# Attention layer over 2,048 nodes: the low part of the softmax weights turned by TensorE instead of by the DMA crossbar

## The edit

The low part `pl` is no longer turned by the crossbar. TensorE turns its 16 blocks of 128 x 128, eight each into banks 4 and 5, read as fp16 (`turn_low`), and ScalarE copies both banks into the buffer that the crossbar used to fill (`low_read`). The high part and the adjacency matrix stay with the crossbar. In the loop, turn_low(t-1) stands between scores(t) and weighted(t-2), and the last one after weighted(T-2), ahead of the second layer's turn16(0). `p_low` waits for TensorE's reads of `pl` instead of for the transfer, weighted(t) waits for both of ScalarE's copies, and turn16(0), which uses bank 4, waits for the last of them.

```diff
--- before.py
+++ after.py
@@ -295,7 +295,7 @@
         adjT_landed = [sem(f"adjT_landed{k}") for k in range(AB)]
         fill_ready, exp_done = sem("fill_ready"), sem("exp_done")
         p_hi, p_lo, sup_hi, sup_lo = sem("p_hi"), sem("p_lo"), sem("sup_hi"), sem("sup_lo")
-        PT_landed = [sem(f"PT_landed{part}") for part in (HI, LO)]
+        PT_landed, lt_mm, lt_read = sem("PT_landed"), sem("lt_mm"), sem("lt_read")
         pv_mm, pv_read, xb_ready, xb_used = sem("pv_mm"), sem("pv_read"), sem("xb_ready"), sem("xb_used")
 
         y_normed = sem("y_normed")
@@ -363,17 +363,16 @@
                 sp.dma_start_transpose(adjT[:, t // TB, :, t % TB * P:(t % TB + 1) * P], adjb[:, t % AB, :]) \
                     .then_inc(adjT_landed[t % AB], 16)
 
-            def turn_p(t, part):
-
-                sp.wait_ge((p_hi, p_lo)[part], 2 * t + 2)
+            def turn_p(t):
+
+                sp.wait_ge(p_hi, 2 * t + 2)
                 wait_from(sp, pv_mm, t - 1)
-                sp.dma_start_transpose(PT(part, t % 2), (ph, pl)[part][:, :]).then_inc(PT_landed[part], 16)
+                sp.dma_start_transpose(PT(HI, t % 2), ph[:, :]).then_inc(PT_landed, 16)
 
             for t in range(AB):
                 turn_adj(t)
             for t in range(T):
-                turn_p(t, HI)
-                turn_p(t, LO)
+                turn_p(t)
                 if t + AB < T:
                     turn_adj(t + AB)
 
@@ -567,12 +566,23 @@
                     if c % 2:
                         ins.then_inc(e_mm, 1)
 
+            def turn_low(t):
+
+                pe.wait_ge(p_lo, 2 * t + 2)
+                wait_from(pe, lt_read, 2 * t)
+                for h in range(2):
+                    for k in range(T // 2):
+                        jt = h * T // 2 + k
+                        ins = nc.tensor.transpose(bank16(4 + h)[:, k * P:(k + 1) * P], pl[:, jt * P:(jt + 1) * P],
+                                                  identb[:, :])
+                    ins.then_inc(lt_mm, 1)
+
             def weighted(t):
 
                 u = t % 2
                 wait_from(pe, pv_read, t - 1)
-                for part in (HI, LO):
-                    pe.wait_ge(PT_landed[part], 16 * (t + 1))
+                pe.wait_ge(PT_landed, 16 * (t + 1))
+                pe.wait_ge(lt_read, 2 * t + 2)
                 for jt in range(T):
                     ins = mm(bank(6 + u), PT(HI, u)[:, jt, :], sup[:, jt, :], start=(jt == 0), stop=False,
                              skip_group_check=True)
@@ -587,8 +597,10 @@
                 group0(n)
             scores(1)
             pe.wait_ge(p0_lo, P0_GROUPS)
+            turn_low(0)
             for t in range(2, T):
                 scores(t)
+                turn_low(t - 1)
                 if t == 2:
                     pe.wait_ge(sup_lo, TB)
                 weighted(t - 2)
@@ -596,6 +608,8 @@
 
                 to = TURN_BANK[g]
                 pe.wait_ge(conv_lo, 2 * g + 2)
+                if g == 0:
+                    pe.wait_ge(lt_read, 2 * T)
                 if g == 2:
                     pe.wait_ge(pv_read, T - 1)
                 if g == 5:
@@ -678,6 +692,7 @@
                         aggregate_tiles(0, 0, f, (jt,))
 
             weighted(T - 2)
+            turn_low(T - 1)
             turn16(0)
             turn16(1)
             project16(0)
@@ -867,8 +882,16 @@
                 run(em[:, t % 2, :], em[:, t % 2, :], ACT.Exp, bias=negm[:, t:t + 1], accum_out=Z[:, t:t + 1]) \
                     .then_inc(exp_done, 1)
 
+            def low_read(t):
+
+                wait_from(act, pv_mm, t - 1)
+                for h in range(2):
+                    act.wait_ge(lt_mm, 2 * t + h + 1)
+                    run(PT(LO, t % 2)[:, h * T // 2:(h + 1) * T // 2, :].rearrange("p a b -> p (a b)"), bank16(4 + h),
+                        ACT.Copy).then_inc(lt_read, 1)
+
             def p_high(t):
-                wait_from(act, PT_landed[HI], 16 * t)
+                wait_from(act, PT_landed, 16 * t)
                 act.wait_ge(exp_done, t + 1)
                 for h in range(2):
                     cols = slice(h * HALF, (h + 1) * HALF)
@@ -905,10 +928,12 @@
             make_fill(2)
             exp_row(1)
             p_high(1)
+            low_read(0)
             make_fill(3)
             for t in range(2, T):
                 exp_row(t)
                 p_high(t)
+                low_read(t - 1)
                 if t + 2 < T:
                     make_fill(t + 2)
                 if t == T - 3:
@@ -916,6 +941,7 @@
                 if t == T - 2:
                     conv_high(range(7, 11))
             conv_high(range(11, 13))
+            low_read(T - 1)
 
             def turned_read(g):
 
@@ -1161,7 +1187,7 @@
                                                accum_out=mx[:, u, h:h + 1]).then_inc(e_read, 1)
 
             def p_low(t, u):
-                wait_from(dve, PT_landed[LO], 16 * t)
+                wait_from(dve, lt_mm, 2 * t)
                 for h in range(2):
                     dve.wait_ge(p_hi, 2 * t + h + 1)
                     cols = slice(h * HALF, (h + 1) * HALF)
```

## What the kernel has to compute

```python
def _L0_gnn_ref(x, adj, weight, bias, node_w, edge_w):
    node_att = softmax(x @ node_w, axis=0)
    h = x @ edge_w                        # 2048 x 256
    e = h @ h.T                           # 2048 x 2048 scores
    e = where(adj > 0, e, -9e15)
    edge_att = softmax(e, axis=1)
    combined_att = node_att * edge_att
    support = x @ weight
    return adj * combined_att @ support + bias

x = _layernorm(x + _L0_gnn_ref(x, adj, ...))
x = _layernorm(x + _L1_gnn_ref(x, adj, adj, ...))   # reads the same adjacency matrix
x = _layernorm(x + _L2_gnn_ref(x, adj, ...))
x = _layernorm(x + _L3_gnn_ref(x, adj, ...))
```

## Where the time went without the edit

| | |
|---|---|
| median of three runs | 824.06 us (818.98 to 829.39) |
| profiled execution, its own time | 820.74 us |
| span of the profiled execution | 818.6 us |
| TensorE (PE) busy | 772.6 us, 94% |
| weight loads (PEld) busy | 507.8 us, 62% |
| VectorE (DVE) busy | 444.4 us, 54% |
| ScalarE (ACT) busy | 335.5 us, 41% |
| transfers issued by SyncE (queue q1) | 33.44 MB, 20.9% of the 16 engines' span |
| granted TensorE clock | 0.993 of full speed |

### Its profile

How to read it: one execution, slowest core, us unless ns; L and a number is a source line. 1 busy time by engine, 2 the same in 40 slices (tenths; PEclk the granted TensorE clock), 3 DMA queues, 4 the chain that set the end, 5 groups by cost and what they waited for, 6 DMA issues and landing times.

```text
span 818.6 us, 11896 instructions
## 1 busy us (share of the span) xinstructions
PE 772.6 (94%) x4288; PEld 507.8 (62%) x4288; DVE 444.4 (54%) x929; ACT 335.5 (41%) x504; POOL 99.8 (12%) x201
## 2 busy tenths in 40 slices
PE   7898988999999999999979999999989999997997
PEld 6776755666678878787835645675664556464443
DVE  4486675578859788888853373221235111113655
ACT  4675445557376464646531234232244322223100
POOL 1012111111220010101011130000002000000443
PEclk9999999999999999999999999999999999999999
DMA  8979999995500000000020000000000000000011
GB/s 226 186 129 177 179 179 170 186 184 105 109 1 14 1 1 2 1 1 1 1 83 1 0 1 0 1 0 0 0 10 17 1 1 0 0 0 1 19 40 45
DMA packets 112572, 42.41 MB, mean 52 GB/s; under 512 B 103313, under 2 KB 109585, under 8 KB 112529
## 3 DMA queue, kind: packets, MB, share of 16 engines
q1 hardware_dynamic: 110224, 33.44, 20.9%
q0 software_dynamic: 2304, 8.39, 6.6%
HBM read 22.95 MB, written 2.10 MB: 31 GB/s over the span
## 4 chain that ended last, share of the span: by engine, by line
issue 40%; PE 39%; DVE 5%; DMA 5%; SPq 4%; ACT 4%; POOL 3%; POOLq 0%; ACTq 0%; DVEq 0%
PE ps L654 11%; PE ps L829 7%; PE ps L779 6%; SPq L370 4%; DMA turned<-pl 4%; PE ps L565 3%; PE ps L577 3%; PE ps L766 3%; PE ps L524 2%; PE ps L579 1%; PE ps L547 1%; ACT em L867 1%; POOL rstd L422 1%; DVE em L1159 1%; ACT ph L875 1%
## 5 line engine op out<-in xcount | busy, mean ns | idle before, releaser
L654 PE MATMUL ps<-adjT,x 128*128 128x512 bf16 (+1 forms) x768 | 174.6, 379 | 6.4 <-DVE x L1399 3.8
L654 PEld LDWEIGHTS ps<-adjT,x 128*128 128x128 f16 x768 | 71.7, 98 | 90.0 <-issue 5.8
L577 PE MATMUL ps<-sup,turned 128*128 128x512 f16 x256 | 85.7, 384 | 7.1 <-DMA turned<-pl 6.4
L1117 DVE TENSOR_TENSOR hh_lo<-hf,hh_hi 128x512 fp32r<-128x512 f32 x32 | 22.1, 692 | 116.6 <-ACT hf L1063 116.6
L801 PE MATMUL ps<-adjT,G 128*128 x384 | 83.6, 379 | 0.4 <-ACT hf L1063 0.4
L703 PE MATMUL ps<-H_hi,es_hi 128*128 128x258 f32 x256 | 76.7, 300 | 2.2 <-DVE es_lo L1117 1.7
L703 PE MATMUL ps<-H_hi,es_lo 128*128 128x258 f32 x256 | 72.4, 283 | 0.0
L703 PE MATMUL ps<-H_lo,es_hi 128*128 128x258 f32 x256 | 72.3, 283 | 0.0
L579 PE MATMUL ps<-sup,turned 128*128 128x256 f16 x256 | 70.6, 276 | 0.0
L801 PEld LDWEIGHTS ps<-adjT,G 128*128 128x128 f16 x384 | 37.3, 98 | 45.4 <-issue 0.9
L1168 DVE SCALAR_TENSOR_TENSOR pl<-em,ph 128x1024 f16<-128x1024 f32 x32 | 41.0, 1322 | 39.2 <-DMA turned<-pl 31.5
(11 more groups left out here) (197 smaller groups left out, 1416.4 us busy)
## 6 DMA issues: line engine op xcount, KB each, us to landing
adjb<-in_adj POOLq DMA_DIRECT2D x16, 512.0 KB, 7.3
x<-in_x SPq DMA_DIRECT2D x4, 512.0 KB, 6.0
out<-adjf SPq DMA_DIRECT2D x16, 128.0 KB, 1.7
adjf<-in_L_gnn_W SPq DMA_DIRECT2D x1, 1024.0 KB, 6.1
W1f<-in_L_gnn_W SPq DMA_DIRECT2D x1, 512.0 KB, 3.9
adjf<-in_L_gnn_W SPq DMA_DIRECT2D x1, 512.0 KB, 3.9
we<-in_L_gnn_edge_w SPq DMA_DIRECT2D x1, 256.0 KB, 3.8
w0x<-in_L_gnn_weight SPq DMA_DIRECT2D x1, 256.0 KB, 7.1
```

Of the source, the lines that this page charges most:

```text
L577: ins = mm(bank(6 + u), PT(HI, u)[:, jt, :], sup[:, jt, :], start=(jt == 0), stop=False, skip_group_check=True)
L654: ins = mm(bank(4 + f), x16[:, part, jt, f * P:(f + 1) * P], adj(b, jt), start=(jt == 0 and part == HI), stop=(jt == T - 1 and part == LO))
```

## Expected

Transfers pace early rounds, TensorE later ones; with the change TensorE paces all at 11.6 us. Start and rounds about 4.3 us late by the fourteenth weighted tile, plus end 2.5, make 6.8; 824.06 + 6.8 is about 830 us, range 821 to 839.

## Timing with the edit

The kernel now needs 1.5% more time.

The changed kernel takes 835.21 us (median of ten runs, 833.48 to 838.04), the kernel before 822.88 us beside it on the same chip (818.98 to 837.38). The ratio is 1.0153 with a 95% interval of 1.0120 to 1.0185: 12.3 us slower. The profiled executions, 820.74 and 835.24 us, lie 14.5 us apart, since that of before is one of its quicker ones. Nearly all of their difference (818.6 to 833.1 us of span) arises before 236 us; what follows is the same work 14 us later.

What follows compares the result with a forecast made beforehand.

Steps and rivals of the forecast that it cites:

- the rounds: First layer's loop: every round 10.7 + 0.92 = 11.6 us; 0.2 us less in eight rounds, 0.9 more in four.
- the start: Loop's start: turn of tile 1 waits for the low part until 60.7; second weighted tile at 73.2, 2.6 us later.
- the end: Loop's end: last turn unhidden, 0.46 us to the first bank, then two ScalarE copies of 1.0 us: about 2.5 us.
- the 11.8 us that the prediction gave each of eight early rounds: Kernel before, second to tenth weighted tile: transfers set the pace, 94.55/8 = 11.8 us a round.
- some 7 in the prediction: Loop rounds: VectorE and ScalarE have room, some 7 us from a score's end to the low part, against over 11.
- The strongest way to slower: Fifteen rounds: unhidden weight loads, or turns held by ScalarE copies and single low buffer, 1.5 us each, 853 us; slower 0.07.

## Looking back

### Why the prediction was right, and by the wrong amounts

The forecast was 830 us (821 to 839), 6 us slower than before, within 2%. Measured were 835.2 us, 12.3 us slower by the medians: the direction and the range held, the size was about half of the true one. The range held by its width: of the three terms the rounds were sized well, the start and the end at half or less of what they cost.

**The main cause.** The loss lies in the tiles at the two ends of the loop, and not in turning the low part by TensorE as such. At the start TensorE has to turn tile 1 before it may do the first weighted tile, stands idle until then and goes on at half clock; at the end it waits for ScalarE's copies of the turned low part. With the low part of tiles 0, 1 and 15 given back to the crossbar and TensorE turning the other thirteen (and the copy of tile 14 moved ahead of the last exponential), the kernel took 825.75 us, 0.9996 of the kernel before (0.9967 to 1.0024), against 1.0153 for the change. In the change's own trace TensorE's three large waits in this layer are there: 5.2 us ahead of the turn of tile 1 (all but 0.4 of it for the low part itself), and, for ScalarE's copies, 1.8 us ahead of weighted tile 14 and 1.7 us ahead of the second layer's first turn.

**The rounds: the sum right, one reading not.** The prediction took 11.6 us for a round, TensorE's own 10.7 and 0.92 for the transposes, and said that the crossbar would bind no more. The trace has 11.60 us and 0.91. TensorE's idle time between 76 and 200 us fell from 6.6 to 0.4 us, and the twelve rounds from the second to the fourteenth weighted tile cost 2.3 us more than before (1.7 forecast; one round took 12.2 us). But the 11.8 us that the prediction gave each of eight early rounds of the kernel before, paced by transfers, is an average that no round had. In its trace the first four took 10.7 to 10.9 us, TensorE's own pace, and the next four 13.1, 13.9, 12.4 and 12.3. In the first of these four TensorE waited 2.1 us for VectorE's maximum and for no transfer (VectorE itself had waited 3.1 us for one); behind the 3.0 us wait for a transfer in the second the granted clock fell to 0.50. So the change costs 0.7 to 0.9 us in each of eight rounds and gives back 4.7 us in four; the sum came out because it started from the total. From a score's end to the low part were 7.8 us (some 7 in the prediction), which left room in a round of 11.6. With two transposes a tile instead of sixteen a round took 10.8 us, so it is TensorE's work that lengthens it. The Trainium skill (TensorE: Matmul & The Clock Gate, Part 4: PE-mode transpose) says that TensorE turns a full 128 x 128 block but leaves it in PSUM, from where it must be copied. The trace agrees: each tile brings two ScalarE copies of about 1 us, hidden in the rounds and bare at the ends.

**The start: sized 2.6 us, measured 5.5 us.** The prediction let the turn of tile 1 start when VectorE had finished the low part, at 60.7 us. It started at 62.09. Of the difference 0.9 us is that ScalarE's chain, and with it the low part, ran later than in the trace of before (the low part was ready at 61.66). The other 0.4 us was overlooked: the turn also needs the two banks empty, and ScalarE empties them of tile 0 only behind the high part of tile 1; the copies ran from 60.03, ten microseconds after the turn that made their data, to 61.95. The largest missing term, 1.7 us, is TensorE's clock, which the prediction left at full speed. It fell to half after the idle 5.2 us: the turn took 1.86 us instead of 0.91, and the first weighted tile 5.9 instead of 5.2. The Trainium skill (TensorE: Matmul & The Clock Gate, Part 1: The HAM clock gate) says that an idle array drops to 1.2 GHz; the rows of this stretch show a granted clock of 0.50 from 62 to 65.3 us. Reordering alone did not repair it: with the first copy ahead of the exponential of tile 1 and the weighted tile ahead of the turn, the second weighted tile came 2.9 us earlier and not 6, because the copy then delayed the exponential by 1.9 us; the kernel took 833.9 us, not clearly less than 835.2. With the low part of tiles 0 and 1 given to the crossbar, on top of the repaired end told below, the second weighted tile came 4.7 us earlier, and the time fell from 830.4 to 825.75 us.

**The end: sized 2.5 us, measured 5.9 us.** The bare turn and two copies of the last tile were foreseen and took 2.6 us (228.27 to 230.89). Two terms were not in the sum. Weighted tile 14 has no score tile ahead of it to hide the copy of its low part, which stands behind the last high part: 1.75 us. And the projection behind the bare copies ran at half clock: 2.76 us for twelve matmuls that took 1.49 us. This last 1.3 us is not a sure price of the bare copies: two other kernels with the same two waits there (1.73 and 0.76 us), the one with only the order at the start changed and the one with two transposes a tile, ran the twelve in 1.49 us. With the last low part turned by the crossbar, and the copy of tile 14 ahead of the last exponential, all of it went: the sixteenth weighted tile started 6.0 us earlier, the twelve matmuls took 1.49 us, and the kernel took 830.4 us.

**The strongest way to slower, not taken.** The prediction named transposes whose weight loads don't hide, or turns held up by ScalarE's copies, at 1.5 us a round. The weight loads did hide: sixteen transposes took 0.91 us at full clock, 57 ns each. A turn was held up by the copies once, at the start, and by 0.4 us.

**What stays open.** The traces of the changed kernel and of the one before put 14.5 us between them, of which 13.8 lie ahead of the sixteenth weighted tile; the last 0.7 us were not traced to a cause. Why ScalarE's chain ran 0.9 us later at the start is open: the exponential of tile 1 started at 55.95 instead of 55.02, but at 55.78 also where the crossbar turned tiles 0, 1 and 15. How much of the gain from giving tiles 0 and 1 back came from ScalarE's missing copies, and how much from the first weighted tile no longer standing behind a turn, was not separated. Nor is it shown in how many executions the projection at the end runs at half clock. The loss of half of the gain in the run with two transposes was read from its waits and one round of 14.3 us alone, not isolated.

### What to carry to other kernels

When work moves from a shared transfer engine to a compute engine inside a pipelined loop, price the first and the last rounds by themselves: twelve steady rounds here cost 2.3 us together, the two ends 11.4. For every buffer that the new step fills, look up who empties it and what stands ahead of that in its engine's order; the copy of tile 14, placed behind the last high part, cost 1.75 us. Price a wait on TensorE with a second value, the one in which the following matmuls run at half clock (1.7 us more behind the wait at the start here). And do not take an average over rounds for the pace of each: eight rounds of 11.8 us on average were four of 10.7 and four of 12 to 14.

### What the runs showed of the hardware

- TensorE's clock was granted at 0.50 behind waits of quite different length: behind 5.2 us at the start, and at the end behind two shorter ones, 1.73 and 0.76 us, with little but transposes between them. The two stretches cost some 1.7 us (turn and weighted tile) and 1.3 us (projection). With tiles 0, 1 and 15 turned by the crossbar the clock was 1.00 in both places. But two other kernels with the same waits of 1.73 and 0.76 us at the end kept 1.00 there.
- The kernel before lost clock too: behind its wait of 3.04 us for a transfer (140.52 us) the granted clock was 0.50 from 142 to 144 us, while behind a wait of 2.00 us (70.58 us) it stayed at 1.00.
- Sixteen TensorE transposes of 128 x 128 fp16 blocks, back to back at a granted clock of 1.00, took 0.91 us, with their sixteen weight loads beside them.
- The kernel that fills the DMA engines in its loop (share 1.03) varied between 818.98 and 837.38 us; the changed one, with a share of 0.71, between 833.48 and 838.04.
